# Gram products of the two heads of a channel tile interleaved between the row halves of TensorE's array, and the attention's output product placed one slot later

**Profiler page.** One profiled execution on the slowest core, in us unless ns is written; L12 is line 12 of the kernel. 1 busy time (PEld: TensorE's weight loads), 2 busy tenths in 40 slices (PEclk: granted clock), 3 DMA queues, 4 the chain that ended last, 5 costly groups with the idle time before them and its releaser, 6 DMA issues.

```text
span 2530.9 us, 36584 instructions
## 1 busy us (share of the span) xinstructions
PE 2342.9 (93%) x11660; PEld 1691.5 (67%) x11661; DVE 978.3 (39%) x3351; ACT 592.0 (23%) x1898; POOL 376.1 (15%) x537
## 2 busy tenths in 40 slices
PE   5998999999999999999999999999999877599998
PEld 3676777777777776777777767777777655355554
DVE  0344244534443444344534443444244332222222
ACT  2112222222222222222222222222222222111111
POOL 0221111111111111111121112111111000111111
PEclk8978999999999999999999999999999999799999
DMA  8201100120012001200120012001100500433333
GB/s 284 84 1 42 52 16 1 43 76 18 1 43 75 18 1 43 75 18 1 43 80 13 1 43 75 18 1 43 51 1 1 220 17 9 155 63 62 66 59 62
DMA packets 34231, 124.91 MB, mean 49 GB/s; under 512 B 6221, under 2 KB 6861, under 8 KB 27566
## 3 DMA queue, kind: packets, MB, share of 16 engines
q1 hardware_dynamic: 25454, 99.36, 11.4%
q0 software_dynamic: 8320, 18.94, 4.1%
q10 hardware_dynamic: 288, 4.46, 0.4%
HBM read 97.23 MB, written 25.51 MB: 48 GB/s over the span
## 4 chain that ended last, share of the span: by engine, by line
PE 89%; DVE 3%; issue 3%; ACT 2%; DMA 1%; POOL 1%; SPq 0%; POOLq 0%; DVEq 0%; ACTq 0%
PE ps L453 36%; PE ps L816 10%; PE ps L586 8%; PE ps L797 4%; PE ps L798 4%; PE ps L788 4%; PE ps L804 3%; PE ps L519 3%; PE ps L623 2%; PE ps L565 2%; PE ps L549 2%; PE ps L550 2%; PE ps L566 1%; PE ps L568 1%; PE ps L598 1%
## 5 line engine op out<-in xcount | busy, mean ns | idle before, releaser
L453 PE MATMUL ps<-space 128*128 128x256 f32 (+7 forms) x4720 | 1022.8, 357 | 67.0 <-ACT space L1082 22.3
L453 PEld LDWEIGHTS ps<-space 128*128 128x128 f32 (+2 forms) x4720 | 724.7, 191 | 276.4 <-issue 112.9
L1311 DVE CUSTOM_DVE_ANT_0 space<-ps,space 128x256 f32<-128x256 f32 x256 | 108.7, 425 | 706.9 <-PE ps L798 507.4
L1076 ACT ACTIVATE space<-space 128x256 f32<-128x256 f32 x256 | 130.1, 508 | 908.3 <-DVE space L1311 908.3
L816 PE MATMUL ps<-space 128*128 128x512 f32 x512 | 289.0, 647 | 33.7 <-ACT space L1087 33.7
L1305 DVE TENSOR_TENSOR space<-ps,space 128x256 f32<-128x256 f32 x256 | 108.1, 422 | 319.6 <-PE ps L788 318.4
L586 PE MATMUL ps<-space 64*128 64x128 f32 x1536 | 228.7, 291 | 0.4
L586 PEld LDWEIGHTS ps<-space 64*128 64x128 f32 x1536 | 192.4, 194 | 34.5 <-issue 18.6
L797 PEld LDWEIGHTS ps<-space 128*128 128x128 f32 x512 | 99.5, 196 | 133.8 <-issue 126.9
L1087 ACT COPY space<-ps 128x128 f32<-128x128 f32 x256 | 68.1, 266 | 426.2 <-PE ps L453 426.2
L1579 POOL TENSOR_SCALAR space<-space 128x1 f32<-128x1 f32 (+1 forms) x80 | 16.3, 204 | 1008.5 <-DVE space L1243 604.2
(11 more groups left out here) (165 smaller groups left out, 2360.0 us busy)
## 6 DMA issues: line engine op xcount, KB each, us to landing
space<-in_w_experts SPq DMA_DIRECT2D x6, 2176.0 KB, 20.3
space<-routed_tokens SPq DMA_DIRECT2D x42, 258.0 KB, 2.6
space<-in_wk SPq DMA_DIRECT2D x8, 1024.0 KB, 4.9
space<-in_wv SPq DMA_DIRECT2D x8, 1024.0 KB, 5.9
space<-in_wr SPq DMA_DIRECT2D x8, 1024.0 KB, 4.9
space<-in_x SPq DMA_DIRECT2D x16, 512.0 KB, 3.7
space<-in_wg SPq DMA_DIRECT2D x8, 1024.0 KB, 5.6
space<-in_wo SPq DMA_DIRECT2D x8, 1024.0 KB, 4.9
```

What stands on the lines that cost most here:

```text
L453: last = mm(dst, a, b, start=(n == 0), stop=(n == len(pairs) - 1))
L1076: fn(prob[u % 2], prob[u % 2], ACT.Exp, bias=negmax[:, u % 4:u % 4 + 1], scale=-1.0, accum_out=psumr[:, u % 4:u % 4 + 1]).then_inc(s["exp_ ...
L1311: nc.vector.tensor_tensor_reduce(out=prob[u % 2], in0=ps[:, 5, 0:T], in1=bias[p][:, u // XH, :], scale=-1.0, scalar=BIG, op0=ALU.add, op1= ...
```

**Old kernel.**

| | before |
|---|---|
| median of 3 runs | 2554.67 us |
| profiled execution, its time | 2532.7 us |
| its span | 2530.9 us |
| PE busy | 2342.9 us (93%) |
| DVE busy | 978.3 us (39%) |
| ACT busy | 592.0 us (23%) |
| POOL busy | 376.1 us (15%) |
| granted TensorE clock, mean | 0.963 |
| PE's share of the chain that ended last | 89% |
| idle before the output product L816, all of it until ScalarE's copy L1087 | 33.7 us |
| Gram products of near levels, L586 | 1536 records, 228.7 us, mean 291 ns |

**Task.**

```python
def stage_1(hidden):                       # 8 heads of 64 channels
    r, k, v, g, w = ...                    # mixed projections, w the decay of each channel and token
    def step(S, inputs):
        r_t, k_t, v_t, w_t = inputs
        kv = k_t[..., :, None] * v_t[..., None, :]
        out_t = einsum('bhn,bhnm->bhm', r_t, u[None, :, :, None] * kv + S)
        return kv + w_t[..., :, None] * S, out_t
    out = scan(step, 0, (r, k, v, w))
    return (group_norm(out) * g) @ W_o
def stage_2(q, ctx, seg_id):               # 16 heads, latent keys and values, window of 9 keys
    scores = where(good, (q_nope @ k_nope + q_rope @ k_rope) * scale, -1e30)
    return (softmax(scores) @ v) @ W_o
def stage_3(x): ...                        # 8 experts, 2 for each token
```

**Modification.** The Gram products, their picks and the product with the values are done once for each channel tile of two heads instead of once for each head. Each pair of matmuls of the two heads reads rows 0 to 63 and rows 64 to 127 of the array and writes banks 2 and 3, one after the other in program order. Products of 64 x 64 become 128 x 64. A pick is one instruction over both heads; `a_near` and `a_far` have one copy for both heads where they had two that alternated. The pieces, nine for each tile, fill slots 14 to 25, and earlier pieces of the front move by about one slot. The output product of slot u - 1, at the end of slot u, becomes that of slot u - 2, behind the scores of slot u. In the last sequence, without a front, queries, scores and transposes alternate between two banks each, and the routing there uses bank 3.

```diff
-            def gram_far(n, h):
-                k, p = divmod(h, 2)
-                rows, at = slice(HS * p, HS * (p + 1)), (HS * p, 0)
+            def gram_far(n, k):
                 q = lev[(k + 1) % 2]
-                if p == 0:
-                    pe.wait_ge(s["k_decayed"], n * KT + k + 1)
-                    pe.wait_ge(s["r_decayed"], n * KT + k + 1)
-                if h == 0:
+                pe.wait_ge(s["k_decayed"], n * KT + k + 1)
+                pe.wait_ge(s["r_decayed"], n * KT + k + 1)
+                if k == 0:
                     pe.wait_ge(s["g_ready"], n * 2 + 2)
                 else:
-                    pe.wait_ge(s["near_picked"], n * (3 * RH) + 3 * (h - 1) + 2)
+                    pe.wait_ge(s["near_picked"], n * (3 * KT) + 3 * k)
                 for t in range(HALF):
                     o = t * P
-                    mm(ps[:, 2, o:o + P], q[rows, 5, o:o + P], q[rows, 5, o:o + P], start=True, stop=True, tile_position=at)
-                    mm(ps[0:64, 2, T + 64 * t:T + 64 * t + 64], q[rows, 6, o:o + 64], q[rows, 6, o + 64:o + P],
-                       start=True, stop=True, tile_position=at)
-                mm(ps[:, 2, 3 * P:4 * P], q[rows, 0, 0:P], q[rows, 0, P:T], start=True, stop=True, tile_position=at).then_inc(s["gram_far"], 1)
-
-            def gram_near(n, h, b):
-                k, p = divmod(h, 2)
-                rows, at = slice(HS * p, HS * (p + 1)), (HS * p, 0)
+                    for p in range(2):
+                        rows = slice(HS * p, HS * (p + 1))
+                        mm(ps[:, 2 + p, o:o + P], q[rows, 5, o:o + P], q[rows, 5, o:o + P],
+                           start=True, stop=True, tile_position=(HS * p, 0))
+                for t in range(HALF):
+                    o = t * P
+                    for p in range(2):
+                        rows = slice(HS * p, HS * (p + 1))
+                        mm(ps[:, 2 + p, T + 64 * t:T + 64 * t + 64], q[rows, 6, o:o + P], q[rows, 6, o + 64:o + P],
+                           start=True, stop=True, tile_position=(HS * p, 0))
+                for p in range(2):
+                    rows = slice(HS * p, HS * (p + 1))
+                    last = mm(ps[:, 2 + p, 3 * P:4 * P], q[rows, 0, 0:P], q[rows, 0, P:T],
+                              start=True, stop=True, tile_position=(HS * p, 0))
+                last.then_inc(s["gram_far"], 1)
+
+            def gram_near(n, k, b):
                 q = lev[(k + 1) % 2]
-                if b == 0 and h >= 1:
-                    pe.wait_ge(s["near_picked"], n * (3 * RH) + 3 * h)
-                elif b == 1:
-                    pe.wait_ge(s["far_copied"], n * RH + h + 1)
-                elif b == 2:
-                    pe.wait_ge(s["near_picked"], n * (3 * RH) + 3 * h + 1)
-                for t in range(HALF):
-                    o = slice(t * P, (t + 1) * P)
-                    for c in range(2):
-                        level = 2 * b + c - 1
-                        left, right = ((kT[rows, k, o], ru[k % 2][rows, o]), (kT[rows, k, o], rT[rows, k, o]))[c] if b == 0 else (
-                            q[rows, level, o], q[rows, level, o])
-                        last = mm(ps[:, 2 + (b + 1) % 2, c * T + t * P:c * T + (t + 1) * P], left, right,
-                                  start=True, stop=True, tile_position=at)
+                if b == 0:
+                    pe.wait_ge(s["far_copied"], n * KT + k + 1)
+                else:
+                    pe.wait_ge(s["near_picked"], n * (3 * KT) + 3 * k + b)
+                for c in range(2):
+                    for t in range(HALF):
+                        o = slice(t * P, (t + 1) * P)
+                        for p in range(2):
+                            rows = slice(HS * p, HS * (p + 1))
+                            level = 2 * b + c - 1
+                            left, right = ((kT[rows, k, o], ru[k % 2][rows, o]), (kT[rows, k, o], rT[rows, k, o]))[c] if b == 0 else (
+                                q[rows, level, o], q[rows, level, o])
+                            last = mm(ps[:, 2 + p, c * T + t * P:c * T + (t + 1) * P], left, right,
+                                      start=True, stop=True, tile_position=(HS * p, 0))
                 last.then_inc(s["gram_near"], 1)
...
+            def gram_piece(n, j):
+                k, q = divmod(j, 9)
+                if q == 0:
+                    gram_far(n, k)
+                elif q == 1 and k + 1 < KT:
+                    after(pe, "o_raw", n * KT + k if k >= 1 else 0)
+                    gaps(n, 2 * k + 2)
+                elif q == 3 and k + 1 < KT:
+                    gaps(n, 2 * k + 3)
+                elif q in (2, 4, 6):
+                    gram_near(n, k, q // 2 - 1)
+                elif q == 8:
+                    values(n, k)
...
-            def slots(i, p, n, r, last_batch=False):
-
+            def slots(i, p, n, r):
+                alone = n is None
                 for u in range(UNITS):
                     if i is not None:
-                        scores(i, u, p)
+                        scores(i, u, p, alone)
+                    if i is not None and u >= 2:
+                        head_output(i, u - 2)
+                    elif r is not None and u < 2:
+                        head_output(r, UNITS - 2 + u)
                     front_a(n, r, 1 - p, u)
                     if i is not None and u >= 1:
-                        prob_transpose(i, u - 1)
+                        prob_transpose(i, u - 1, alone)
                     elif r is not None and u == 0:
                         prob_transpose(r, UNITS - 1)
                     if i is not None and u + 1 < UNITS:
-                        head_query(i, u + 1, p)
+                        head_query(i, u + 1, p, alone)
                     front_b(n, r, 1 - p, u)
                     if i is not None and u >= 1:
-                        weigh(i, u - 1, p)
+                        weigh(i, u - 1, p, alone)
                     elif r is not None and u == 0:
                         weigh(r, UNITS - 1, 1 - p)
                     front_c(n, r, 1 - p, u)
-                    if i is not None and u >= 1:
-                        head_output(i, u - 1)
-                    elif r is not None and u == 0:
-                        head_output(r, UNITS - 1)
                 if n is not None:
                     head_query(n, 0, 1 - p)
...
-            def pick_near(n, h, b):
+            def pick_near(n, k, b):
 
                 if b == 0:
-                    wait_apart(dve, "far_copied", n * RH + h + 1)
+                    wait_apart(dve, "far_copied", n * KT + k + 1)
                 else:
-                    wait_apart(dve, "near_picked", n * (3 * RH) + 3 * h + b)
-                wait_apart(dve, "gram_near", n * (3 * RH) + 3 * h + b + 1)
-                a = a_near[h % 2].rearrange("p t n -> p (t n)")
-                bank = 2 + (b + 1) % 2
-                nc.vector.copy_predicated(a, pick[:, 2 * b, :], ps[:, bank, 0:T]).then_inc(s["level_picked"], 1)
-                wait_apart(dve, "level_picked", (n * RH + h) * 3 + b + 1)
-                nc.vector.copy_predicated(a, pick[:, 2 * b + 1, :], ps[:, bank, T:2 * T]).then_inc(s["near_picked"], 1)
+                    wait_apart(dve, "near_picked", n * (3 * KT) + 3 * k + b)
+                wait_apart(dve, "gram_near", n * (3 * KT) + 3 * k + b + 1)
+                a = a_near.rearrange("p a t n -> p a (t n)")
+                shape = [P, 2, T]
+                nc.vector.copy_predicated(a, pick[:, 2 * b, :].unsqueeze(1).to_broadcast(shape), ps[:, 2:4, 0:T]).then_inc(s["level_picked"], 1)
+                wait_apart(dve, "level_picked", n * (3 * KT) + 3 * k + b + 1)
+                nc.vector.copy_predicated(a, pick[:, 2 * b + 1, :].unsqueeze(1).to_broadcast(shape), ps[:, 2:4, T:2 * T]).then_inc(s["near_picked"], 1)
...
+            def gram_piece(n, j):
+                k, q = divmod(j, 9)
+                if q in (2, 4, 6):
+                    pick_near(n, k, q // 2 - 1)
+                elif q == 5 and k + 1 < KT:
                     decay_queries(n, k + 1)
-                if q == 2 and p == 1 and k >= 1:
+                elif q == 1 and k >= 1:
+                    group_stats(n, k - 1)
+                elif q == 3 and k >= 1:
                     group_norm(n, k - 1)
-                if q == 4 and p == 0 and k >= 1:
-                    group_stats(n, k - 1)
...
+        def query_bank(u, alone):
+            return 0 if alone and u % 2 else 4
+
+        def score_bank(u, alone):
+            return 1 if alone and u % 2 else 5
+
+        def turn_bank(u, alone):
+            return 2 if alone and u % 2 else 6
```

More of the change, by code:

```diff
@@ L61 @@
 UNITS = HALF * XH
-HEADS_FROM = 13
+GRAMS_FROM, GRAMS_TO = 14, 26
 def constants():
@@ L170, in program @@
         ru = [ar.take(T) for _ in range(2)]
-        a_near = [tiles(HALF * P, HALF) for _ in range(2)]
-        a_far = [ar.take(P) for _ in range(2)]
```

(137 more changed lines are left out.)

263 lines of the change are left out of this document (125 added, 138 removed).

**Outcome.** Faster: a run takes 5.7% less time than it did.

The kernel took 2407.66 us (median of 4 runs, 2403.22 to 2412.77) against 2552.71 us before: a ratio of 0.943, 95% interval 0.940 to 0.946, or 145 us less.

The account below looks back on a forecast made before the run. The prediction took TensorE, busy for 93% of the span, to bound the kernel. Its terms, 144 - 64 + 23 + 28 = 131 us, took 2555 us to about 2425 us, between 2355 and 2500.

Parts of the forecast that it names:

- Side by side: Near and far Gram products: matmuls on the two row halves partly overlap, 10.1 to 5.6 us a pair of heads, 144 us saved.
- New waits: Picks over both heads and the value product waiting for its pair's last picks: 2 us a pair, 64 us given back.
- Gram part: Gram products and picks for each pair of heads: 144 us gained by overlap, 64 us given back to waits.
- The output product: Its wait disappears where a front runs, 23 us; later output and double banks hide waits in the last sequence, 28 us.
- later output and double banks: Last sequence's slots of 4.73 us: both hide 0.57 us idle before the weighing and 0.35 us before the output product, 28 us.

**Why the forecast of 2425 us came near, and where its terms were off.**

The measured time was 2408 us, 145 us less than before; the forecast was 131 us less. Its terms were 144 us gained by the Gram products, 64 us given back to waits for picks, and 51 us gained by the output product. The last of these sizes was far off and the cost of a slower clock was missing. They partly cancelled, so that the sum came this near is in part luck.

**What caused the outcome.** Two parts, tried apart. The kernel before with the output product moved alone took 2467 us, 80 us less (ratio 0.968). The new Gram products without that move took 2543 us, only about 11 us less (ratio 0.9966, 0.9935 to 0.9997). Together they took 145 us off, 54 us more than the sum: the move is worth 80 us without the new Gram products and 135 us with them, and the new Gram products are worth 11 us without the move and about 60 us with it. So the main cause of the measured gain is that the output product no longer waits at the end of a slot for ScalarE's copy: without the move nearly nothing is left.

**Side by side.** The step that neighbouring matmuls on the two row halves overlap was right. Sixteen records of near Gram products take 1.09 us, as eight of one half did, and all Gram products of the seven sequences with attention beside their front took 132 us from start to start instead of 280 us. That is 5.3 us for each tile of two heads where 4.5 us had been forecast, 169 us for 32 tiles. The overlap of the near products was complete; the forecast had left 5.6 of 10.1 us for a tile, and 4.7 us were left. The far products fell by more than overlap can give, from 3.50 to 1.32 us for two heads; what the products of 128 x 64 in place of 64 x 64 and what the new order did there was not tried apart. With all matmuls of one half ahead of those of the other the kernel took 45 us longer, and 80 us longer where VectorE's last picks of each tile had been placed first. The Trainium skill says in "TensorEngine Tiling (Array Packing)", section "Key Properties", that different tiles can load weights and multiply in parallel; by these rows the trace agrees.

**New waits.** The step that picks over both heads would hold up the value product was right in kind. The waits for picks are 92.0 us (68.0 before the value product and 24.0 before near products) against 7.9 us before the value product and nearly none before near ones, 84 us more and not 64. In the first sequence's front, where no attention runs beside, they are 18 us and eat nearly all that the Gram products gained there.

**The clock, left out.** The forecast priced a wait at its length. In the trace TensorE's granted clock goes to 0.5 within 2 us of the end of 27 of the 28 waits before the value product in these seven sequences, and the same scores take 0.85 us where they took 0.43 us. Over the profiled executions (1 - clock) x span is 144 us after and 94 us before (1 - 0.963 of 2531 us), 50 us more, and 46 of these lie in the seven sequences. Executions of one kernel differ in this: the kernel before took from 2530 us at a clock of 0.963 to 2562 us at 0.950. Between the median executions the loss is about 150 against 118 us, 32 us more. With VectorE's last picks of a tile placed ahead of its query and division, the wait before the value product fell by 50 us, the clock's loss by 64 us, and the kernel took 2293 us, 115 us less. "TensorE: Matmul & The Clock Gate" in the Trainium skill, section "HAM oscillation — how this bites in real kernels", describes TensorE gaps that recur in a loop and throttle the clock each time; these rows agree, for 27 of 28 gaps.

With that the Gram part can be added up. To the 169 us come about 12 us, as there are four groups fewer for each tile and TensorE takes about 0.1 us longer to get into one (from the four records of the next head's query it is 0.54 us to a near group and 0.45 us to other work). Without the move of the output product all recorded waits together are 128 us longer than before, 33 more waits of the output product each lose 0.28 us beyond what is recorded, 9 us, and the clock's loss between median executions is 38 us larger: 181 - 128 - 9 - 38 = 6 us, beside 11 us measured. On top of the move the waits are 90 us longer and the clock's loss 43 us larger: 181 - 90 - 43 = 48 us, beside about 60 us measured. The forecast had 80 us there.

**The output product.** This was the term that was mis-sized most: 51 us forecast, 80 us by itself and 135 us on top of the Gram part. Two things were missed. First, it summed recorded idle time of 0.35 us a slot, while the output product started 1.06 us after a weighing whose records need 0.43 us, so that 0.63 us were lost. Second, it took the two parts of the change as independent. The new Gram layout has no TensorE work behind the weighing in one of three slots; without the move the output product waits in 128 places for 45.5 us, not in 95 for 33.7 us, and the weighing's wait nearly doubles too, to 42.0 us. Between the kernel without the move and the kernel after all recorded waits fall by 91 us, 78 of them at these two places, the 0.28 us (0.63 less 0.35) that each of the 128 loses beyond its record add 36 us, and the clock's loss falls by 163 - 144 = 19 us: 146 us, where the two profiled executions lie 144 us apart and the medians 135.

In the last sequence, where 28 us were forecast for later output and double banks, a slot went from 4.73 to 3.62 us, 35 us in all. Double banks had no part in it: with single banks these slots took 119.8 us instead of 119.9 us.

What the accounts leave open: they work with recorded waits and mean clocks, and single terms may be off by ten microseconds or more. The earlier pieces of the front moved by a slot together with the Gram products, and that was not tried apart. Why some of these waits are followed by a longer stretch at half clock than others was not tried.

**What to carry to other kernels.**

Price a wait on TensorE from start to start, not by its recorded idle time, and look at the clock behind it: here a wait of 2 us cost about twice its length. Before adding the terms of a change with several parts, ask which of them fills or opens the gap of another; here one part alone brought 11 us and the other alone 80 us, both together 145 us. When an engine's results gate the bottleneck, the order of its own queue is the first thing to try: placing one pair of picks of each tile earlier on VectorE brought 115 us.

**What the runs showed of the hardware.**

Matmuls on rows 0 to 63 and 64 to 127, two heads, banks 2 and 3, overlapped completely at 128 columns in float32: 16 records in 1.09 us, the two of a pair starting 7 ns apart. The forecast read from eight records of one half in 1.09 us that they follow each other every 136 ns. Inside such a group their starts lie 112 ns apart, as do those of records over all rows (0.44 us for four); the first record takes 0.21 us to the second, and the last 0.20 us to the next work, once for each group.

Part of the overlap comes without alternation. With the halves in two blocks a group of 16 took 1.64 us, and starts of the second block stood among those of the first. "TensorE: Matmul & The Clock Gate" in the Trainium skill, section "The mechanism", says that matmuls start and end in program order. The recorded starts of a far group in that run differ from it across the two halves: the first record of the second block starts at 657.57 us and the last 64 x 64 record of the first block at 657.68 us. Here the measurement decides.

Drops of the granted clock to 0.5 came within 2 us of the end of 27 of 28 waits of about 2.1 us in slots where TensorE was otherwise busy. The waits of 0.57 and 0.35 us that came in every slot of the last sequence before the change were followed by none; the one drop in that sequence followed a wait of 2.38 us. Waits are not all that such drops follow: the kernel before has nine in its seven sequences with no recorded wait in the 9 us ahead of them, and what brought these was not tried.
